# Mamba stage of a perceiver block: the skip term xc·D summed on TensorE, one gate product per block, the factor one half folded into W_out

### Which function is being tuned?

```python
def _mamba_fwd(x, W_in, conv_w, conv_b, W_x, W_dt, b_dt, A_log, D, W_out):
    xz = x @ W_in
    x_e, z = jnp.split(xz, 2, axis=-1)
    ...
    xc = silu(xc)                       # after a causal convolution of 4 taps
    ...
    deltaA = jnp.exp(delta[..., None] * A[None, None])
    deltaB_x = delta[..., None] * Bmat[:, :, None, :] * xc[..., None]
    ...
    _, H = lax.associative_scan(combine, (deltaA, deltaB_x), axis=1)
    y = jnp.einsum('bldn,bln->bld', H, Cmat) + xc * D[None, None, :]
    y = y * silu(z)
    return y @ W_out
```

### Which lines change?

xc·D is now computed by ScalarE, one block ahead, into a tile `xD`, and enters the block's sum as the first of 17 matmuls with the identity. VectorE's two gate instructions per block become one product of the PSUM sum with the gate. The factor one half is applied once to W_out, by two VectorE instructions of 128 x 2048 in slot 86 of the first quarter, before any state runs; the output projection waits for these instead of for the load of W_out.

```diff
@@ -770,7 +770,7 @@
             acc = sb("conv_sum", [P, 2, QT])
             prod = sb("tap_product", [P, 2, QT])
             th = sb("tanh", [P, 2, QT])
-            gsum = sb("y_sum", [P, QT])
+            xD = sb("xc_D", [P, QT])
             spc = sb("log_rest", [P, QT])
             NA = 3
             dA = sb("dA", [P, NA, QT])
@@ -801,6 +801,7 @@
             zg, xs = sem("gate_done"), sem("xc_done")
             bc_mm, bc_cp = sem("x_dbl_done"), sem("x_dbl_copied")
             d_mm = sem("dt_done")
+            xD_ok, wo_ok = sem("xc_D_ready"), sem("wout_halved")
             abs_ok = sem("abs_ready")
             d_rd = sem("dt_read")
             u_ok = sem("exp_done")
@@ -988,7 +989,7 @@
 
                         if js[0] == 0:
                             pe.wait_ge(yo, 2 + JD * (q + 1))
-                            pe.wait_ge(wo_in, 16)
+                            pe.wait_ge(wo_ok, 1)
                             if TQ * q + t:
                                 pe.wait_ge(o_ad, TQ * q + t)
                             if q + 1 < NQ:
@@ -1003,9 +1004,11 @@
                         J = JD * q + j
                         if n == 0:
                             pe.wait_ge(yo, J + 1)
+                            pe.wait_ge(xD_ok, J + 1)
+                            pe.matmul(bankY[j % 2][:, 0:QT], ident[:, :], xD[:, :], start=True, stop=False)
                         pe.wait_ge(hc_ok, 4 + J * N + n + 1)
                         pe.matmul(bankY[j % 2][:, 0:QT], ident[:, :], hc[:, n % 4, :],
-                                  start=(n == 0), stop=(n == N - 1)).then_inc(y_mm, 1)
+                                  start=False, stop=(n == N - 1)).then_inc(y_mm, 1)
                         if q > 0 and N * j + n in OUT:
                             t, jo = OUT[N * j + n]
                             out_part(q - 1, t, (jo,))
@@ -1068,6 +1071,14 @@
                     def exp_abs(q, u, k):
                         act.wait_ge(abs_ok, JD * q + u + 1)
                         act.activation(uq(q)[:, u, :], uq(q)[:, u, :], ACT.Exp, scale=-1.0).then_inc(u_ok, 1)
+
+                    def scale_xc(q, j):
+
+                        if JD * q + j:
+                            act.wait_ge(y_mm, 4 + N * (JD * q + j - 1) + 1)
+                        act.wait_ge(xs, 2 + (JD * (q + 1) if j == 0 else JD * q + j + 1))
+                        act.activation(xD[:, :], xc[:, q % 2, j, :], ACT.Copy,
+                                       scale=chan[:, j, CD:CD + 1]).then_inc(xD_ok, 1)
 
                     def slot(q, T):
                         for what, every, places in (
@@ -1089,6 +1100,10 @@
                         if j in (0, JD // 2) and n == 0:
                             act.wait_ge(dl_ok, 2 * q + 1 + (j > 0))
                             act.wait_ge(neg_ok, 2)
+                        if i == 0:
+                            scale_xc(0, 0)
+                        if n == 6 and JD * q + j + 1 < JD * NQ:
+                            scale_xc(*divmod(JD * q + j + 1, JD))
                         act.wait_ge(sc, i + 1)
 
                         act.activation(batches(dA[:, i % NA, :])[:, :, 1:S], batches(delta[:, q % 2, j, :])[:, :, 1:S],
@@ -1136,6 +1151,13 @@
                             dve.tensor_tensor(dl, dl, spc[:, :], ALU.add).then_inc(part_ok, 1)
 
                     def slot(q, T):
+                        if q == 0 and T == D0:
+                            dve.wait_ge(wo_in, 16)
+                            for h in range(2):
+                                w = Wout[:, JD // 2 * h:JD // 2 * (h + 1), :]
+                                c.count(dve.tensor_scalar(w, w, 0.5, None, ALU.mult))
+                            dve.wait_ge(chain, c.base + c.k)
+                            dve.sem_inc(wo_ok, 1)
                         for what, first, every, parts in ((gate_z, GATE_Z, UNIT, 1), (gate_x, GATE_X, UNIT, 1), (log_rest, D0 + 6, DUNIT, 3)):
                             for part in range(parts):
                                 for u in units(T, first + part, every):
@@ -1166,18 +1188,11 @@
                         last["bx"][n] = c.count(dve.tensor_tensor(bx[i % NX], dx,
                                                                   BC[:, q % 2, 0, n, :], ALU.mult))
 
-                    def gate_y(q, j, part):
-
-                        if part == 0:
-                            dve.wait_ge(y_mm, 4 + N * (JD * q + j + 1))
-                            dve.wait_ge(yo, 2 + JD * q + j)
-                            last["gate"] = c.count(dve.scalar_tensor_tensor(
-                                gsum[:, :], xc[:, q % 2, j, :], chan[:, j, CD:CD + 1], bankY[j % 2][:, 0:QT],
-                                ALU.mult, ALU.add))
-                        else:
-                            dve.wait_ge(chain, last["gate"])
-                            g = yz[:, q % NY, j, :]
-                            dve.scalar_tensor_tensor(g, gsum[:, :], 0.5, g, ALU.mult, ALU.mult).then_inc(yo, 1)
+                    def gate_y(q, j):
+
+                        dve.wait_ge(y_mm, 4 + N * (JD * q + j + 1))
+                        g = yz[:, q % NY, j, :]
+                        dve.tensor_tensor(g, bankY[j % 2][:, 0:QT], g, ALU.mult).then_inc(yo, 1)
 
                     def add_out(q, t):
 
@@ -1193,8 +1208,8 @@
                             drive(0, 0, 0)
                         need = last["bx"][n]
                         before, after = divmod(JD * q + j - 1, JD), divmod(JD * q + j + 1, JD)
-                        if i >= N and n in (5, 6):
-                            gate_y(*before, n - 5)
+                        if i >= N and n == 5:
+                            gate_y(*before)
                         if q > 0 and N * j + n in ADD_OUT:
                             add_out(q - 1, ADD_OUT[N * j + n])
                         if n < N - 1:
@@ -1217,8 +1232,7 @@
 
                     for t in range(3):
                         count_x(t)
-                    for part in range(2):
-                        gate_y(NQ - 1, JD - 1, part)
+                    gate_y(NQ - 1, JD - 1)
                     for t in range(3, 5):
                         count_x(t)
                     for t in range(TQ):
```

### What did one profiled run look like?

One profiled execution on the slowest core, in us unless ns is written; L12 is line 12 of the kernel. 1 busy time (PEld: TensorE's weight loads), 2 busy tenths in 40 slices (PEclk: granted clock), 3 DMA queues, 4 the chain that ended last, 5 costly groups with the idle time before them and its releaser, 6 DMA issues. The chain is left out here.

```text
span 1892.1 us, 26892 instructions
## 1 busy us (share of the span) xinstructions
PE 1680.0 (89%) x7634; PEld 1271.1 (67%) x7634; DVE 1384.1 (73%) x2411; ACT 1081.0 (57%) x1945; POOL 543.9 (29%) x705
## 2 busy tenths in 40 slices
PE   6899999999999986688799899878873999999996
PEld 4488888888888874465366457434352788888884
DVE  4255556555565562399999999999953899999995
ACT  2644444444444433666666566555522788888884
POOL 0200000000000002278688678667723011111011
PEclk9899999999999997799789879879975999999998
DMA  5000001000012004411211201200056076445112
GB/s 206 28 28 29 29 28 56 28 28 28 28 41 76 1 1 105 157 46 45 90 34 56 90 23 45 90 0 1 1 196 223 18 243 217 161 161 166 27 29 61
DMA packets 87568, 138.01 MB, mean 73 GB/s; under 512 B 11040, under 2 KB 43952, under 8 KB 87456
## 3 DMA queue, kind: packets, MB, share of 16 engines
q1 hardware_dynamic: 81840, 123.73, 19.2%
q0 software_dynamic: 5648, 13.37, 3.4%
HBM read 225.22 MB, written 20.92 MB: 130 GB/s over the span
## 5 line engine op out<-in xcount | busy, mean ns | idle before, releaser
L1007 PE MATMUL bankY<-state_C,ident 128*128 128x256 f32 x1024 | 363.9, 456 | 85.4 <-POOL state_C L926 82.4
L926 POOL TENSOR_TENSOR state_C<-state,BC_rows 128x256 f32<-128x256 f32 x512 | 389.8, 761 | 168.6 <-DVE state L1208 158.8
L1208 DVE TENSOR_TENSOR_SCAN state<-dA,bank_dx 128x256 f32<-128x256 f32 x512 | 345.0, 674 | 13.2 <-DVE bank_dx L1166 8.2
L1007 PEld LDWEIGHTS bankY<-state_C,ident 128*128 128x128 f32 x1024 | 188.3, 211 | 240.7 <-POOL state_C L926 194.3
L1094 ACT ACTIVATE dA<-delta,channel_params 128x252 f32<-128x252 f32 x512 | 248.3, 502 | 131.3 <-DVE state L1208 129.2
L661 DVE TENSOR_REDUCE neg_max<-bankS 128x1 f32<-128x512 f32 x128 | 88.3, 690 | 213.6 <-PE bankS L526 208.2
L1166 DVE TENSOR_TENSOR bank_dx<-bank_dx,BC_rows 128x256 f32<-128x256 f32 x512 | 210.7, 412 | 1.1
L262 PE MATMUL bankJ<-Wv_HL,ctxT_HL 128*128 128x512 f32 x768 | 195.1, 404 | 1.5 <-DVE ctxT_HL L275 1.5
L262 PE MATMUL bankJ<-ctxT_HL,Wk_HL 128*128 128x512 f32 x768 | 192.2, 399 | 0.0
L855 POOL DMA_DIRECT2D channel_params<-in_L_attn_A_log x1 | 0.9, 913 | 628.7 <-POOLq L491 628.7
L262 PEld LDWEIGHTS bankJ<-Wv_HL,ctxT_HL 128*128 128x128 f32 x768 | 144.4, 193 | 32.4 <-issue 1.9
(11 more groups left out here) (223 smaller groups left out, 2724.2 us busy)
## 6 DMA issues: line engine op xcount, KB each, us to landing
Ve<-in_L_ffn_V SPq DMA_DIRECT2D x25, 2048.0 KB
We<-in_L_ffn_W SPq DMA_DIRECT2D x25, 2048.0 KB
Woe<-in_L_ffn_W_out SPq DMA_DIRECT2D x25, 2048.0 KB
ctx_rows<-in_ctx SPq DMA_DIRECT2D x16, 1024.0 KB, 5.5
Win<-in_L_attn_W_in SPq DMA_DIRECT2D x64, 256.0 KB, 2.9
BC_rows<-bc_scratch SPq DMA_DIRECT2D x16, 1024.0 KB, 10.6
slot_rows_scratch<-zeros SPq DMA_DIRECT2D x23, 258.0 KB, 6.5
slot_rows<-slot_rows_scratch SPq DMA_DIRECT2D x23, 256.0 KB, 2.7
```

What stands on the lines that cost most here:

```text
L926: pl.tensor_tensor(hc[:, n % 4, :], hs[:, n % 4, :], BC[:, q % 2, 1, n, :], ALU.mult).then_inc(hc_ok, 1)
L1007: pe.matmul(bankY[j % 2][:, 0:QT], ident[:, :], hc[:, n % 4, :], start=(n == 0), stop=(n == N - 1)).then_inc(y_mm, 1)
L1208: dve.tensor_tensor_scan(hs[:, n % 4, :], dA[:, i % NA, :], bx[i % NX], 0.0, ALU.mult, ALU.add).then_inc(sc, 1)
```

### How fast was the old version?

| | |
|---|---|
| median of 3 runs | 1893.08 us (1889.43 to 1894.84) |
| profiled execution | 1893.84 us, span 1892.1 us |
| mean granted TensorE clock | 0.928 of full speed |
| TensorE matmul busy, whole span | 1680.0 us (89%) |
| VectorE busy, whole span | 1384.1 us (73%) |
| ScalarE busy, whole span | 1081.0 us (57%) |
| GpSimd busy, whole span | 543.9 us (29%) |
| scans of the Mamba stage | first starts at 807.2 us, last at 1383.6 us |

### Did it help?

The kernel now needs 1.0% less time.

The changed kernel took 1873.59 us (median of 4 runs, 1871.83 to 1874.6) against 1892.86 us before: a ratio of 0.9897, interval 0.9886 to 0.9909, about 19.3 us less.

What follows compares the result with a forecast made beforehand. The prediction took VectorE to bound the stretch where the change acts: 20 us saved there, less 4 us given back by TensorE, made 16 us less, 1877 us, range 1869 to 1887.

Steps and rivals of the forecast that it cites:

- VectorE as the limit: In the scan stretch VectorE, busy 39.05 and 39.90 of 40 us, sets the pace; removed time comes off nearly in full.
- The saving per block: On VectorE, 654 and 455 ns instructions go, one of 402 ns comes; after overlap about 630 ns, 20 us for 32 blocks.
- Halving W_out in a gap: Two VectorE instructions of 2048 columns, about 4.6 us, fit its 7.96 us wait between last xc and first delta.
- The 4 us given back by TensorE: In projection stretches of two quarters, TensorE may become the limit through the added identity matmul, giving back about 4 us.
- The way to the slower side: TensorE already paces projection stretches; its added matmul in some 24 blocks costs 14 us, about 1900 us; chance of slower 0.05.

### Why was the prediction right in its main sum and one term was not?

**The main cause.** The change made the kernel 19.3 us faster because VectorE paces the stretch of the scans and lost one instruction in each of 32 blocks, and because its remaining gate product, with one input in PSUM, no longer waits for GpSimd. Between the first and the last scan 576.4 us became 557.1. With only the waits taken away, by keeping the sum in PSUM while both gate instructions stayed, that stretch was 569.7 us: 6.7 us are the waits, and the other 12.6 us the instruction, less what the added work cost.

**VectorE as the limit: right.** The prediction read from 39 to 40 busy us in 40, and from 13.2 us of idle time ahead of 512 scans, that time taken from VectorE comes off the end. With VectorE's two gate instructions put back while all added work stayed, the kernel took 1895.33 us, 0.9999 to 1.0018 of the time before.

**The saving per block: right in kind, one term 5% too high.** Forecast were 630 ns, 654 + 455 - 402 ns less an overlap of 80 ns; the scan stretch shrank by 19.3 / 32 = 0.60 us per block. The 654 ns were the mean of 28 blocks and were used for 32; over all 32 the old instruction had 623 ns, with which the same sum gives 0.60 us, 19 us in all. Taking the new instruction's price from a row with the same kinds of operands (402 ns) met the measured 401 ns. The prediction did not say why the old one was long; it priced it by its mean, waits included, and that these waits would go with it was not argued: to that extent the match is luck. Its median was 413 ns but its longest 947 ns, because with both inputs in SBUF it waited for GpSimd's product in progress; with one input moved to PSUM none took over 425 ns.

**Halving W_out in a gap: right, its price too high.** Forecast were 4.6 us, scaled up from an instruction of 256 columns, which the prediction took for a product and which adds two constants; 2.35 us were measured, and VectorE waited another 7.02 us behind them.

**The 4 us given back by TensorE: wrong, and this is the step that failed.** The prediction took 37.95 busy us in 40 for a TensorE near its limit and set 4 us against the saving, without a working for their size; this is why it came out at 16 us less where 19.3 were measured. With the skip term's matmul and copy taken out of the changed kernel the stretch of the scans was 556.7 us against 557.1, so they cost about 0.4 us. What misled was the busy time. These are matmuls of the kernel before in a stretch that carries projections of the next quarter (start us, us of the pair of records):

```profile
1012.66 0.59 PE L1007 MATMUL bankY<-state_C,ident 128*128 128x256 f32 x2
1013.09 0.59 PE L944 MATMUL bank_x<-xnT,Win 128*128 128x256 f32 x2
1013.52 0.59 PE L1007 MATMUL bankY<-state_C,ident 128*128 128x256 f32 x2
```

A pair lasts 0.59 us, but the next one starts 0.43 us after it started: records overlap, and the union of them closes gaps that could still take work. The count of records is the better measure. With the matmul done four times TensorE filled 40.00 of 40 us with 171 records; the kernel before had 154 in a stretch with projections, 16 of them the longer ones of 512 columns as in the full one, so it was at 90% and not 95%, and the changed kernel with 167 stays just under the limit.

**The way to the slower side: it did not come about.** It needed a TensorE that already paces. Of the kernels that were run only the one with four matmuls per block reached that: it took 1882.53 us, 8 to 9 us more than the change, and its scans 5.7 us more.

**What stays open.** The 0.4 us for the additions, and the 6.7 us for the waits, are from one profiled execution of each kernel. With VectorE's two instructions put back, 1.5 us of waits for GpSimd went away and 0.9 us of the stretch, which makes the additions an estimated 0.6 us; by the interval of the times they could cost up to 3.4 us there. The waits are 3.4 to 7.0 us by the times. The kernel without the skip term took 1877.19 us, with two of its four runs near 1873 us and two near 1881; what lengthened the latter is not shown. The higher granted clock, 0.942 against 0.928, is not a cause of the gain: at 0.938 with VectorE's two instructions put back there was none, and with the sum kept in PSUM the stretch shrank by 6.7 us at 0.929.

### What carries over to other kernels?

Where one engine is busy for 39 of 40 us, as VectorE was here, and hardly idle before its costly lines, price a change by what it takes from that engine's stream, start to start, and take the new instruction from a row with the same kinds of operands. A line whose mean lies far above its median on VectorE, while GpSimd works, is worth a look at its inputs: with one of them in PSUM the same instruction fell from a mean of 623 to 408 ns. Judge the room on TensorE by records per stretch against a stretch known to be full and with the same mix of shapes, not by the busy share alone.

### What did the runs show of the hardware that was not expected?

- Keeping an intermediate sum in PSUM instead of SBUF, with the same instructions, was worth 6.7 us in the scan stretch (576.4 to 569.7).
- The in-place product of 128 x 2048 float32 with a constant in SBUF took 1220 ns, while an instruction of 256 columns with two constants took 276 ns: 4.4 times as long for 8 times the columns.
- The mean granted clock of the profiled executions was 0.928 before, 0.942 with one matmul more per block and 0.948 with four, but also 0.941 in the changed kernel without the added matmul. Between these kernels the time did not follow the clock: 1882.53 us with four matmuls, 1873.59 us with one. What sets the clock is not shown.
